# A language-model tower on one core: the score block across the diagonal moves from VectorE's mask to a ScalarE copy

**Profile.** The page is one execution under the profiler, slowest core; times in us unless marked ns, Lnnn a source line. Parts: engine busy times, 40 slices in busy tenths (PEclk is TensorE's granted clock), DMA queues, the critical chain, the costliest instruction groups (busy, mean ns, idle before and its releaser), DMA issues.

```text
span 1549.1 us, 25196 instructions
## 1 busy us (share of the span) xinstructions
PE 1402.8 (91%) x7774; PEld 946.1 (61%) x7775; DVE 810.3 (52%) x2513; ACT 600.2 (39%) x1126; POOL 442.0 (29%) x473
## 2 busy tenths in 40 slices
PE   3999998999999999999888988888888989799995
PEld 2788887666766766766545555554545555466663
DVE  5467766400000000001459888887889887645443
ACT  1344443322122122123355354635463544345553
POOL 5436533310000000004354224241423021026655
PEclk9999998999999999999999999998999999999997
DMA  6301102344234233241113010111011013225321
GB/s 236 93 18 46 33 34 78 104 132 142 85 117 137 85 125 129 85 133 65 35 34 107 31 42 32 39 37 34 31 39 69 1 42 103 70 64 162 98 89 38
DMA packets 74287, 119.03 MB, mean 77 GB/s; under 512 B 10114, under 2 KB 56945, under 8 KB 73042
## 3 DMA queue, kind: packets, MB, share of 16 engines
q1 hardware_dynamic: 58754, 81.14, 16.4%
q0 software_dynamic: 15440, 36.73, 7.1%
HBM read 81.91 MB, written 41.07 MB: 79 GB/s over the span
## 4 chain that ended last, share of the span: by engine, by line
PE 71%; DVE 13%; issue 8%; ACT 4%; POOL 1%; DMA 1%; DVEq 0%; POOLq 0%; ACTq 0%; SPq 0%
PE banks L1573 14%; PE banks L1562 14%; PE banks L1650 4%; PE banks L1361 4%; PE banks L516 4%; PE banks L1664 4%; PE banks L1420 4%; PE banks L1396 3%; PE banks L1373 3%; DVE lin_x_area L2019 2%; PE banks L533 2%; PE banks L1429 2%; PE banks L574 2%; DVE lin_w_area L2007 2%; PE banks L584 2%
## 5 line engine op out<-in xcount | busy, mean ns | idle before, releaser
L1573 PE MATMUL banks<-lin_w_area,all_big 128*128 128x256 f32 x1024 | 225.7, 381 | 2.4 <-ACT all_big L1854 1.9
L1562 PE MATMUL banks<-lin_xT_area,lin_w_area 128*128 128x512 f32 x512 | 223.6, 593 | 2.4 <-ACT lin_xT_area L1863 1.4
L1573 PEld LDWEIGHTS banks<-lin_w_area,all_big 128*128 128x128 f32 x1024 | 193.2, 190 | 32.6 <-issue 5.6
L1854 ACT ACTIVATE all_big<-banks,all_b1T 128x512 f32<-128x512 f32 x128 | 87.8, 687 | 319.5 <-PE banks L1562 319.5
L1727 ACT ACTIVATE lin_w_area<-banks,all_f_shift,all_f_scale 128x512 f32<-128x512 f32 x128 | 99.5, 777 | 220.9 <-PE banks L1361 220.9
L1562 PEld LDWEIGHTS banks<-lin_xT_area,lin_w_area 128*128 128x128 f32 x512 | 96.8, 190 | 117.4 <-issue 92.7
L1373 PE MATMUL banks<-lin_w_area 64*128 64x256 f32 x512 | 91.8, 430 | 51.3 <-DVE lin_x_area L2019 51.3
L1373 PEld LDWEIGHTS banks<-lin_w_area 64*128 64x128 f32 x512 | 40.9, 186 | 150.7 <-issue 115.9
L2270 DVE TENSOR_TENSOR lin_y_area<-banks,lin_b_area 128x256 f32<-128x256 f32 x64 | 27.2, 425 | 194.2 <-PE banks L1573 194.2
L2019 DVE TENSOR_TENSOR lin_x_area<-banks,all_causal 128x768 f32<-128x768 f32 x128 | 121.5, 950 | 13.2 <-DVE lin_rn L120 2.6
L1396 PE MATMUL banks<-lin_x_area,lin_vz 128*32 128x256 f32 (+1 forms) x1024 | 112.9, 343 | 6.7 <-DVE lin_xT_area L2034 3.9
(11 more groups left out here) (327 smaller groups left out, 2480.6 us busy)
## 6 DMA issues: line engine op xcount, KB each, us to landing
lin_w_area<-in_L_ffn_W_dram SPq DMA_DIRECT2D x32, 1024.0 KB, 7.6
rows_moe<-lin_w_area SPq DMA_DIRECT2D x8, 1024.0 KB, 11.6
lin_x_area<-rows_moe SPq DMA_DIRECT2D x16, 512.0 KB, 9.2
out_moe<-lin_y_area POOLq DMA_DIRECT2D x16, 512.0 KB, 9.0
lin_xn<-rows_moe SPq DMA_DIRECT2D x39, 128.0 KB, 2.1
all_big<-in_L_ffn_expert_w_dram SPq DMA_DIRECT2D x8, 512.0 KB, 7.5
lin_y_area<-all_h SPq DMA_DIRECT2D x8, 512.0 KB, 4.1
lin_late_area<-in_L_ffn_expert_w_dram SPq DMA_DIRECT2D x8, 512.0 KB, 5.4
```

Of the source, the lines that this page charges most:

```text
L1562: ins = pe.matmul(H_BANKS[n % 2], W1[q][:, k, n * P:(n + 1) * P], mxT[q][:, k, :], start=k == 0, stop=k == DC - 1)
L1573: ins = pe.matmul(Y_BANKS[t % 2][:, 0:D], hT[q][:, k, t * P:(t + 1) * P], W2[q][:, k, :], start=k == 0, stop=k == HC - 1)
```

**Starting point.**

| what | value |
|---|---|
| median of 3 runs | 1546.88 us (1544.55 to 1551.14) |
| profiled execution, its own time | 1550.67 us |
| its span in the trace | 1549.1 us |
| busy over the span: TensorE, VectorE, ScalarE, GpSimd | 1402.8, 810.3, 600.2, 442.0 us |
| 897 to 965 us, one pair of the stage: TensorE, VectorE, ScalarE | 62.14, 58.36, 34.24 us of 68.00 |

**Reference program.**

```python
fused = poly * prf * sqw          # features: proj**2 times a clipped exp(proj)
kv_cum = jnp.cumsum(kv_prod, axis=2) + kv_s[:, :, None]
k_cum = jnp.cumsum(kc, axis=2) + k_s[:, :, None]
ctx = jnp.einsum('bhtf,bhtfd->bhtd', qc, kv_cum)
den = jnp.maximum(jnp.einsum('bhtf,bhtf->bht', qc, k_cum), 1e-06)
out_c = ctx / den[..., None]
```

**Change tried.** ScalarE copies the block across the diagonal from PSUM to the SBUF tile, one instruction of 2x128 elements per partition for both heads, issued one unit ahead of the mask and before ScalarE's feature parts of unit u+4. VectorE's mask takes the two blocks on the diagonal, 2x2x128 elements, and waits for the copy where it waited for the scores.

```diff
+        def copy_cross(j, u):
+
+            act.wait_ge(s["a_made"], made(j, u, "a_made"))
+            act.wait_ge(s["av_made"], freed(j, u))
+            act.activation(attn[u % AT_RING][:, :, 1, :], a_banks(u)[:, :, P:2 * P], ACT.Copy)\
+                .then_inc(s["a_crossed"], 1)
...
                     copy_values(j, q, u // HALF - 1)
+                if u + 1 < UNITS or prepare:
+                    copy_cross(j, u + 1)
                 if u + LEAD < UNITS or prepare:
                     feature_parts(j, u + LEAD)
...
             feature_parts(0, u)
+        copy_cross(0, 0)
         pair(0, 0, False, False, True, True)
...
         def mask(j, u):
 
-            dve.wait_ge(s["a_made"], made(j, u, "a_made"))
+            dve.wait_ge(s["a_crossed"], made(j, u))
             dve.wait_ge(s["av_made"], freed(j, u))
             dve.tensor_tensor(
-                attn[u % AT_RING][:].rearrange("p h b t -> p h (b t)"), a_banks(u)[:, :, 0:3 * P],
-                c.causal[:].rearrange("p b t -> p (b t)").unsqueeze(1).to_broadcast([P, 2, 3 * P]),
-                ALU.mult).then_inc(s["a_masked"], 1)
+                attn[u % AT_RING][:, :, 0:3:2, :],
+                a_banks(u)[:, :, 0:3 * P].rearrange("p h (b t) -> p h b t", b=3)[:, :, 0:3:2, :],
+                c.causal[:, 0:3:2, :].unsqueeze(1).to_broadcast([P, 2, 2, P]), ALU.mult).then_inc(s["a_masked"], 1)
```

More of the change, by code:

```diff
@@ L1030, in middle @@
             "logits_ready nbest_ready prob_ready took_ready r_made slots_ready kept rows_sent "
-            "f_made ex_ready pr2_ready clipped feat_ready a_made a_masked av_made").split()
+            "f_made ex_ready pr2_ready clipped feat_ready a_made a_crossed a_masked av_made").split()
     s = {n: sem(n) for n in SEMS}
```

**Predicted.** The prediction took masks on VectorE to bind in part of the linear-attention stage's units and TensorE in the rest. Shorter masks' 16 us less 2 us for ScalarE's copies gave net 14 us: 1532 us, range 1516 to 1546.

**Outcome.** Faster: a run takes 1.2% less time than it did.

The changed kernel takes 1527.76 us (median of 4 runs, 1527.1 to 1529.03) against 1546.97 us before (4 runs): 19.2 us less, ratio 0.9875 with a 95% interval of 0.986 to 0.9891. That lies in the predicted range, on the predicted side, and 4 us under the predicted 1532 us.

What follows compares the result with a forecast made beforehand.

Steps and rivals of the forecast that it cites:

- that term: Linear-attention masks: 768 to 512 elements saves VectorE 32.9 us over 128 units; half the units counted, 16 us off the path.
- The forecast's reason: Late VectorE carries its delay over several units until it catches up, so half the units count, not 33 of 93.
- The copy: ScalarE's added PSUM copies, 0.38 us each, 49 us in all, mostly hidden while feature products run; 2 us taken, 6 at worst.
- The strongest counter-case: Copies behind ScalarE's long work delay masks: 29 us lost against 16, ending at 1560 us; slower by over 0.5%: 0.09.
- a net 14 us: Whole kernel: 16 us gained by shorter masks, 2 us lost to VectorE waiting for ScalarE's exponential; 1532 us predicted.

**Why the prediction was right.**

**The main cause: VectorE's mask became shorter, and VectorE binds in nine of the 16 units of a pair.** With the mask cut from 768 to 512 elements and no copy at all, the kernel took 1530.76 us against 1547.16 us, 16.4 us less. The prediction put that term at 16 us: 0.257 us for each mask (measured 0.949 to 0.684, so 0.265 us), 32.9 us over 128 units, half of it on the path. A unit is two heads of one sequence, with one mask, and 16 units make a pair of sequences; the time from each mask to the next in the trace shows which half. In units 1, 2, 5, 7 and 10 to 14 of the four middle pairs, counted from 0, the sum fell from 35.99 to 33.53 us a pair in that run, 0.27 us a unit on average, a mask's whole saving. In the other seven it gave nothing. The forecast's reason, that a late VectorE carries its delay over several units, fits: more units gained than the third in which TensorE was seen waiting for a mask. But no row gave the half itself, so that it came so near is in part luck.

**Where the other half went.** In units 3 and 4 the work that ends last is a chain in which the mask has no part. TensorE's feature product lets ScalarE go on to its exponential and then to weighing another pair's rows; the end of the weighing starts two additions on GpSimd; and beside those VectorE's clip and multiplication of features take about 2 and 2.9 us instead of 0.42 and 0.69. VectorE, GpSimd's additions and, of ScalarE, the exponential, the weighing and the copy, in units 3 and 4 of one pair up to the mask of unit 5, before:

```profile
1003.32 0.78 ACT L1727 ACTIVATE lin_w_area<-banks,all_f_shift,all_f_scale 128x512 f32<-128x512 f32 x1 [4.09 <-PE banks L1361]
1003.74 0.95 DVE L2019 TENSOR_TENSOR lin_x_area<-banks,all_causal 128x768 f32<-128x768 f32 x1
...
1005.66 0.95 DVE L2019 TENSOR_TENSOR lin_x_area<-banks,all_causal 128x768 f32<-128x768 f32 x1
1005.71 1.69 ACT L1754 ACTIVATE lin_late_area<-lin_late_area,lin_gate_now 128x256 f32<-128x256 f32 x4
...
1007.59 2.36 POOL L1219 TENSOR_TENSOR lin_late_area<-lin_late_area 128x1024 f32<-128x1024 f32 x1 [16.43 <-ACT lin_late_area L1754]
1008.10 2.13 DVE L2007 TENSOR_SCALAR lin_w_area<-lin_w_area 128x512 f32<-128x512 f32 x1 [1.49 <-ACT lin_w_area L1727]
1010.25 2.36 POOL L1223 TENSOR_TENSOR all_h<-all_h,lin_late_area 128x1024 f32 x1 [0.30 <-POOL lin_late_area L1219]
1010.27 2.89 DVE L2012 TENSOR_TENSOR lin_w_area<-lin_w_area 128x512 f32<-128x512 f32 x1
...
1015.73 0.94 DVE L2019 TENSOR_TENSOR lin_x_area<-banks,all_causal 128x768 f32<-128x768 f32 x1
```

After:

```profile
993.88 0.78 ACT L1727 ACTIVATE lin_w_area<-banks,all_f_shift,all_f_scale 128x512 f32<-128x512 f32 x1 [3.41 <-PE banks L1361]
994.02 0.68 DVE L2029 TENSOR_TENSOR lin_x_area<-banks,all_causal 128x512 f32<-128x512 f32 x1
...
996.27 1.69 ACT L1761 ACTIVATE lin_late_area<-lin_late_area,lin_gate_now 128x256 f32<-128x256 f32 x4
997.86 0.36 ACT L1735 ACTIVATE lin_x_area<-banks 128x256 f32<-128x256 f32 x1
...
998.14 2.36 POOL L1219 TENSOR_TENSOR lin_late_area<-lin_late_area 128x1024 f32<-128x1024 f32 x1 [16.57 <-ACT lin_late_area L1761]
998.26 0.69 DVE L2029 TENSOR_TENSOR lin_x_area<-banks,all_causal 128x512 f32<-128x512 f32 x1 [2.24 <-PE banks L1400]
998.92 1.86 DVE L2017 TENSOR_SCALAR lin_w_area<-lin_w_area 128x512 f32<-128x512 f32 x1
1000.80 2.35 POOL L1223 TENSOR_TENSOR all_h<-all_h,lin_late_area 128x1024 f32 x1 [0.30 <-POOL lin_late_area L1219]
1000.82 2.88 DVE L2022 TENSOR_TENSOR lin_w_area<-lin_w_area 128x512 f32<-128x512 f32 x1
...
1006.28 0.67 DVE L2029 TENSOR_TENSOR lin_x_area<-banks,all_causal 128x512 f32<-128x512 f32 x1
```

From the exponential to the end of the weighing it is 4.08 us in both kernels, and from GpSimd's start to the mask of unit 5 it is 8.14 us in both. Before, the mask of unit 4 (1005.66) ran early in that time; after, it waits 2.24 us. The profile puts this wait down to TensorE's value products, but the mask starts 0.04 us after the copy ends (997.86 + 0.36 to 998.26), the copy stands behind the weighing in ScalarE's order, and the records of VectorE's queue have the wait for the value products passed at 995.59 us. So it is a wait for the copy, and it cost nothing here: with the short mask and no copy the two units took the same 12.32 us on average.

In unit 9 GpSimd's two multiplications run beside VectorE's feature steps and hold them up. The timeline of VectorE and GpSimd, unit 9 of one pair, before:

```profile
1188.70 4.00 POOL L1236 TENSOR_TENSOR lin_late_area<-lin_late_area,lin_rn 128x1024 f32<-128x1024 f32 x2 [8.55 <-DVEq L2099]
1188.75 0.96 DVE L2019 TENSOR_TENSOR lin_x_area<-banks,all_causal 128x768 f32<-128x768 f32 x1 [0.43 <-DVE lin_rn L120]
1189.63 1.28 DVE L2007 TENSOR_SCALAR lin_w_area<-lin_w_area 128x512 f32<-128x512 f32 x1
1190.94 2.31 DVE L2012 TENSOR_TENSOR lin_w_area<-lin_w_area 128x512 f32<-128x512 f32 x1
...
1194.85 0.96 DVE L2019 TENSOR_TENSOR lin_x_area<-banks,all_causal 128x768 f32<-128x768 f32 x1 [0.40 <-DVE all_h L2108]
1195.73 0.42 DVE L2007 TENSOR_SCALAR lin_w_area<-lin_w_area 128x512 f32<-128x512 f32 x1
1196.18 0.69 DVE L2012 TENSOR_TENSOR lin_w_area<-lin_w_area 128x512 f32<-128x512 f32 x1
```

After:

```profile
1172.47 0.69 DVE L2029 TENSOR_TENSOR lin_x_area<-banks,all_causal 128x512 f32<-128x512 f32 x1 [0.23 <-DVE lin_rn L120]
1172.49 4.00 POOL L1236 TENSOR_TENSOR lin_late_area<-lin_late_area,lin_rn 128x1024 f32<-128x1024 f32 x2 [8.56 <-DVEq L2109]
1173.08 1.62 DVE L2017 TENSOR_SCALAR lin_w_area<-lin_w_area 128x512 f32<-128x512 f32 x1
1174.73 2.31 DVE L2022 TENSOR_TENSOR lin_w_area<-lin_w_area 128x512 f32<-128x512 f32 x1
...
1178.57 0.69 DVE L2029 TENSOR_TENSOR lin_x_area<-banks,all_causal 128x512 f32<-128x512 f32 x1 [0.33 <-DVE all_h L2118]
```

The clip, 0.42 us undisturbed, takes 1.28 us before and 1.62 us after, and the multiplication 2.31 us instead of 0.69 in both. The mask ends 0.27 us sooner and the clip takes 0.34 us longer, and in both kernels the features are done about 0.55 us after GpSimd's 4.00 us. The unit lasts 6.10 us before and after. The other units that gained nothing (0, 6, 8 and 15) are not taken apart here. The Trainium skill's page SBUF — State Buffer (SBUF: two separate sides) says that VectorE and GpSimd share a pair of ports that one instruction holds exclusively while the other blocks, where VectorE's works in a mode with two ports or reads two operands from SBUF while GpSimd reads SBUF. These rows fit that, with 0.42 us against 1.62 us for the same instruction.

**The copy: about the size forecast, though hardly clear of noise.** The prediction said that the copies run mostly while ScalarE would have waited for the feature products, and put them at 2 us. Measured: 2.2 us. The short mask took 1525.78 us without the copies and 1528.01 us with them, both with the same order of VectorE's additions. ScalarE's wait for the products fell from 169.3 to 129.0 us between 800 and 1236 us, and 36.7 us of copies took its place, with a new wait of 17.0 us in front of them. The 2.2 us are a difference of medians whose intervals overlap, and with the mask in full the copies made a difference of only 1.0 us (1542.12 without them, 1543.14 us with them). How much is the copy and how much the mask's waits for it is not known.

**The strongest counter-case had its mechanism and not its price.** It said that copies behind long work of ScalarE would hold masks back and cost 29 us. That happened: in unit 4 above the copy stands behind 1.69 us of weighing, and over the whole stage the profile has 29.6 us of the mask's waiting for the copy in 17 units, besides the waits that it puts down to the value products. But these waits were hardly on the path: without any copy the kernel was 2.2 us faster and not 29. In unit 4 that is shown; of the others, which lie mostly in unit 0 of a pair and in the last units of the stage, only the sum is known.

**The step that was missing: where VectorE makes the numbers it waits for.** The prediction counted engine time and waits only, and ended at a net 14 us. The change also replaced a wait that needed a number of its own by one that shares a number with its neighbour. An addition on VectorE's own queue thereby left the place in front of the mask, where in some units it stood behind the wait for VectorE's preceding step. Made alone, with the full mask and no copy, that move took the kernel from 1547.17 to 1542.12 us; on top of the short mask it took it from 1530.76 to 1525.78 us. So the sum is 16.4 us from the mask and 5.0 us from the moved addition, less 2.2 us for the copies: 19.2 us, against the forecast 16 less 2. That this comes out at the measured 19.2 us is no check, since the three steps lead through the same runs from one kernel to the other; the check is that the move was worth the same 5 us with either mask. The forecast was right in its mechanism, and its total was 5 us short for this one term.

**The clock.** Before, TensorE's granted clock in the stage was 0.97 and after 0.99, and its busy time fell from 507.89 to 498.90 us for the same work. That goes along with the shorter waits for masks and can't be split from them here. It doesn't carry the gain alone: one execution of the kernel before had a mean granted clock of 0.981 over the whole run and took 1545.2 us, and the four executions of the changed kernel, at the same 0.981, took 1527.1 to 1529.03 us.

**What to carry to other kernels.**

When work moves between engines, find the stretches in which the relieved engine binds, and count its saving there in full and elsewhere as nothing: here nine of 16 units gave 0.27 us each, and half of 32.9 us was gained. A new wait in a trace, here 29.6 us of the mask for the copy, is not yet a cost; take away what is waited for and see whether the end moves. And compare the queues' own instructions too: here a wait on a number that the loop already held was 5 us cheaper than one that needed an addition in front of the mask.

**What was not expected of the hardware.**

A register addition in front of an instruction of VectorE, carrying the wait for VectorE's step before, showed as 0.19 us between the end of that step and the instruction, against 0.03 to 0.04 us where the instruction carries the wait itself. That is so in units 8, 11 and 13 of a pair. In units 6, 9, 10, 12 and 14 taking the addition away brought the mask 0.07 to 0.20 us nearer to the step before, and in the other eight next to nothing. Moving it was worth 5.0 us in 1547, in front of 64 masks, since only the four middle pairs run in a loop and need numbers from registers. With the mask in full, the averages of those pairs show 1.20 us for each (75.97 to 74.77 us), 4.8 us for the four, of which the shorter gaps in front of the masks make 3.9 us. The Trainium skill's page Advanced Engine Details and Errata (Sequencer Loop) describes the sequencer as queueing engine instructions, which then wait for their semaphores in the queue, and as executing control instructions itself, while other engine instructions can be read and queued. An addition stuck behind a semaphore that keeps the mask from being queued would make the 0.19 us, though by the page's last point the mask need not be held up; no run here separates this from other costs of the addition.
